# Late weights in two parts in later expert turns, and four of six low parts of the first expert on VectorE

**Profile.** How to read it: one execution, slowest core, us unless ns; L and a number is a source line. 1 busy time by engine, 2 the same in 40 slices (tenths; PEclk the granted TensorE clock), 3 DMA queues, 4 the chain that set the end, 5 groups by cost and what they waited for, 6 DMA issues and landing times. The chain is left out here.

```text
span 801.5 us, 15051 instructions
## 1 busy us (share of the span) xinstructions
PE 670.4 (84%) x5000; PEld 521.6 (65%) x5001; DVE 500.0 (62%) x1145; ACT 316.4 (39%) x544; POOL 251.3 (31%) x275
## 2 busy tenths in 40 slices
PE   1459999999999988832979999998849899999986
PEld 1246767666675756521868888887737677777764
DVE  3567798898889757253555444446435777777551
ACT  2225856557484762430122222221113444344330
POOL 2222415334142431052462000045235344442210
PEclk9868999999999998655998999999968999999996
DMA  8393101010500000002980000085010011110000
GB/s 194 99 354 111 28 1 40 0 39 13 183 1 14 15 1 14 2 13 63 346 296 20 26 26 26 26 289 176 14 40 23 25 40 39 39 40 27 27 14 13
DMA packets 50823, 55.27 MB, mean 69 GB/s; under 512 B 19264, under 2 KB 46816, under 8 KB 48992
## 3 DMA queue, kind: packets, MB, share of 16 engines
q1 hardware_dynamic: 41184, 30.86, 12.9%
q0 software_dynamic: 7200, 23.07, 8.3%
q10 hardware_dynamic: 2400, 0.84, 0.4%
HBM read 39.30 MB, written 15.47 MB: 68 GB/s over the span
## 5 line engine op out<-in xcount | busy, mean ns | idle before, releaser
L1479 DVE TENSOR_TENSOR act_rows<-act_rows,eps 128x512 f32<-128x512 f32 x38 | 26.1, 687 | 76.3 <-PE eps L1531 56.0
L1529 PE MATMUL eps<-high_w,ehT_high 128*128 x152 | 61.0, 401 | 8.5 <-issue 5.3
L852 DVE TENSOR_REDUCE qs<-ps_att 128x4 fp32r<-128x1024 f32 (+1 forms) x48 | 57.1, 1220 | 15.0 <-PE ps_att L1107 15.0
L1530 PE MATMUL eps<-low_w,ehT_high 128*128 x152 | 60.5, 398 | 0.0
L1531 PE MATMUL eps<-high_w,ehT_low 128*128 x152 | 60.4, 397 | 0.0
L1346 POOL TENSOR_TENSOR low_w<-raw_w,high_w 128x1024 fp32r<-128x1024 f32 x18 | 43.2, 2426 | 34.6 <-DMA raw_w<-in_L_ffn_expert_wv 21.3
L450 POOL TENSOR_TENSOR qk<-rope_a,rope_b 128x512 f32<-128x512 f32 x16 | 23.0, 1439 | 88.1 <-DVE rope_b L842 88.1
L604 ACT ACTIVATE probs<-ps_att 128x1024 f32<-128x1024 f32 x48 | 47.8, 1027 | 7.1 <-PE ps_att L1129 7.0
L1449 ACT ACTIVATE act_rows<-eps 128x512 f32<-128x512 f32 x38 | 22.8, 599 | 69.2 <-PE eps L1531 69.1
L1449 ACT ACT_TABLE_LOAD x8 | 10.3, 1283 | 91.9 <-PE eps L1531 91.9
L858 DVE RECIPROCAL y_rec<-ps_att 128x256 f32<-128x256 f32 x16 | 28.1, 1757 | 28.9 <-PE ps_att L1155 28.5
(11 more groups left out here) (318 smaller groups left out, 1911.9 us busy)
## 6 DMA issues: line engine op xcount, KB each, us to landing
slots<-zeros SPq DMA_DIRECT2D x1, 8576.0 KB, 28.0
high_w<-in_L_ffn_expert_wv POOLq DMA_DIRECT2D x6, 1024.0 KB, 10.1
raw_w<-in_L_ffn_expert_wv POOLq DMA_DIRECT2D x6, 1024.0 KB, 14.5
high_w<-in_L_ffn_expert_proj POOLq DMA_DIRECT2D x3, 1024.0 KB, 6.4
raw_w<-in_L_ffn_expert_proj POOLq DMA_DIRECT2D x3, 1024.0 KB, 8.6
rows<-slots SPq DMA_DIRECT2D x19, 128.0 KB, 2.0
slots<-out_rows SPq DMA_DIRECT2D x19, 128.0 KB, 1.7
ctx_in<-in_ctx SPq DMA_DIRECT2D x8, 256.0 KB, 2.9
```

The source lines that it names most:

```text
L852: nc.vector.tensor_reduce(minus, ps_att[half][:, :, :].rearrange("p b (i k) -> p b i k", k=w), AX.X, ALU.max, negate=True).then_inc(s_max[ ...
L1529: nc.tensor.matmul(to, hT_high[lane][:, cc, :], high_w[:, these], start=cc == 0, stop=False)
L1530: nc.tensor.matmul(to, hT_high[lane][:, cc, :], low_w[:, these], start=False, stop=False)
```

**Starting point.**

| | before |
|---|---|
| time, median of 3 runs | 801.08 us (798.6 to 804.91) |
| time of the profiled execution | 804.06 us |
| its span in the profile | 801.5 us |
| mean granted TensorE clock, share of full speed | 0.918 |
| TensorE busy (PE) | 670.4 us, 84% of the span |
| VectorE busy (DVE) | 500.0 us, 62% |
| ScalarE busy (ACT) | 316.4 us, 39% |
| GpSimd busy (POOL) | 251.3 us, 31% |
| attention stage | up to about 365 us |
| expert stage | about 371 to 585 us |

**Task.**

```python
# second layer: causal attention, then 4 experts, one for each row
x = x + tanh(g_ffn[0]) * L0_ffn(layernorm(x))
def _moe(x, ln_w, ln_b, router_w, expert_wv, expert_proj):   # C=256, Dff=1024, E=4
    h = _layernorm(x, ln_w, ln_b)
    expert_idx = argmax(h @ router_w, axis=-1)
    for e in range(E):
        gate_raw, value = split(h @ expert_wv[e], 2, axis=-1)
        y = gate_raw * sigmoid(gate_raw) * value @ expert_proj[e]
        out = out + where(expert_idx == e, y, 0.0)
# third and fourth layer: their weights are the "late" ones
x = x + tanh(g_xattn[1]) * L1_xattn(layernorm(x), ctx)   # q_w, k_w, gate_w, gate_b, norm_w
x = x + tanh(g_ffn[1]) * L1_ffn(layernorm(x))            # Wg, ln_scale, ln_bias, W1, b1, W2, b2
```

**Change tried.** It has two parts. In the expert stage the late weights are no longer loaded between the rows of turns 1 and 2. SyncE first does the stores of turns 0 and 1 and the row loads of turns 2 and 3, then waits until the rows of turn 3 have landed and issues the first six weights (`q`, `k`, `gate`, `ln_s`, `ln_b`, `choose`), stores turn 2, loads the rows of turn 4, waits until those have landed, issues the other weights (`up`, `up_b`, `down`, `down_b`, `norm_col`, `norm_row`, `gate_row`), and goes on with the store of turn 3 and the rows of turn 5. At the end of the attention stage VectorE makes four of the first expert's low parts (0 and 2 ahead of the second residual, 1 and 3 behind the third) instead of three, and GpSimd two (4 and 5), both behind the power of the last sequence's norm, where before one of its three stood ahead of it.

```diff
-        FIRST_ORDER, FIRST_POOL, FIRST_DVE = (0, 2, 1, 3, 4, 5), (0, 2, 4), (1, 3, 5)
+        FIRST_ORDER, FIRST_POOL, FIRST_DVE = (0, 2, 1, 3, 4, 5), (4, 5), (0, 2, 1, 3)
...
                 work(a, bias_share)
-                if s is None and e is not None:
-                    first_expert_low(FIRST_POOL[:1])
                 work(e, x2_power)
                 if s is None and e is not None:
-                    first_expert_low(FIRST_POOL[1:])
+                    first_expert_low(FIRST_POOL)
                 work(r, rope_add, 1)
...
                 if s is None and e is not None:
-                    first_expert_low(FIRST_DVE[:1])
+                    first_expert_low(FIRST_DVE[:2])
                 work(e, residual2)
...
                 work(e, residual3)
                 if s is None and e is not None:
-                    first_expert_low(FIRST_DVE[1:])
+                    first_expert_low(FIRST_DVE[2:])
...
             load(1, range(LANES))
-            for lane in range(LANES):
-                sp.wait_ge(rows_in[lane], 32)
-            g["late"]["load"](sp)
-            with sp.Fori(2, turns) as it:
+            with sp.Fori(2, 4) as it:
+                store(it - 2, range(LANES))
+                load(it, range(LANES))
+            for part in range(2):
+                for lane in range(LANES):
+                    sp.wait_ge(rows_in[lane], 16 * (4 + part))
+                g["late"]["load"](sp, part)
+                store(2 + part, range(LANES))
+                load(4 + part, range(LANES))
+            with sp.Fori(6, turns) as it:
                 store(it - 2, range(LANES))
                 load(it, range(LANES))
...
-    def load(eng):
-        for name, source in sources.items():
+    def load(eng, part):
+        for name, source in list(sources.items())[6 * part:6 + 8 * part]:
             if name == "up":
```

**After the run.** New time over old: 0.9959, so close to no change.

| | before | after |
|---|---|---|
| time, median of 20 runs | 800.99 us (797.51 to 805.64) | 798.19 us (792.89 to 802.0) |
| ratio, 95% interval | | 0.9959 (0.9940 to 0.9978) |
| time of the profiled execution | 804.06 us | 792.89 us |
| its span | 801.5 us | 791.1 us |
| TensorE busy | 670.4 us | 663.1 us |

The gain is real but small: the interval of the ratio is 1.8 to 4.8 us of 801, and the forecast was 6.9.

A forecast was written before the change was run, and what follows sets the result against it. TensorE sets the pace where the change acts, standing still where rows or VectorE come late. 801.1 - 5.3 - 1.3 = 794.5 us, put at 794.2 as a little less is lost if VectorE is not slowed in turn 2; range 790.0 to 799.0.

The forecast's parts named there:

- The small term: End of attention stage: without GpSimd's piece a tiny VectorE operation takes about 0.2 us, not 1.52; chain moves up 1.3 us.
- VectorE's additional piece: End of attention stage: VectorE's extra piece falls where it waits for TensorE's projection, and costs nothing.
- The large term: End of turn 1: 4.03 us wait for turn 2's rows plus 2.4 us of lower clock, 6.4 together; 5.3 us gained.
- The rest of 1.1 us: End of turn 1: a short wait for VectorE, slowed by GpSimd's low parts, remains; about the 1.10 us between turns 0 and 1.
- The risk of the other side: Second part's small transfers hold SyncE, rows of two later turns come late: 806.2 us; slower by over 1% given 0.05.

The follow-up runs named there:

- GpSimd kept clear: Changed kernel, with GpSimd waiting before low parts of expert 1 and expert 2's up weights until VectorE split the rows: 796.22 us, ratio to before 0.9892; again 798.45 us, 0.9936.

**Why the prediction was wrong.**

The prediction was 794.2 us, 6.9 less than before; measured were 798.19 us against 800.99, ratio 0.9959 (0.9940 to 0.9978), a gain of 1.8 to 4.8 us. The direction was right and so were the two places where time was gained; the larger of its two terms was mis-sized.

**The small term, 1.3 us at the end of the attention stage, was right.** The forecast was that one low part less on GpSimd would let a small VectorE operation run at its own speed and move the chain of power, norm, router and scatter up. That operation took 0.17 us after and 1.52 before, and the way from the first high part to the issue of the first expert rows fell from 30.28 to 28.93 us. In five profiles with the new split it was 28.92 to 28.94, in three with the old one 30.25 to 30.31. VectorE's additional piece was hidden, as forecast.

**The large term, 5.3 us for the gap ahead of turn 2, was the step that failed: it was worth 2.9 us.** The forecast added the 4.03 us in which TensorE waited for the rows of turn 2 to 2.4 us of lower clock behind it, and kept 1.1 us as a rest. What was measured, from the first turned rows of the expert stage to the first down product of turn 2: 65.60, 64.56 and 64.53 us in three executions with the late weights ahead of turn 2's rows (two of the unchanged kernel and one with only the low parts split anew), mean 64.9; 62.55 and 61.40 in two with the change, mean 62.0.

The term was read from one execution in which TensorE happened to reach the gap early. Cut at the first down product of turn 1, the stretch behind the cut, which holds the gap, took 26.15 us in that execution and 21.70 and 21.93 in the other two; with the change it took 20.34 and 20.36. So the gap was worth 5.8 us in the execution that was read, close to the 5.3 of the forecast, but 1.4 and 1.6 in the others, 2.9 on average. The stretch ahead of the cut was the reverse: 39.45 us in the execution that was read, 42.86 and 42.60 in the others, 42.21 and 41.04 with the change. The forecast of 5.3 us amounts to 60.3 for the whole stretch (65.60 less 5.3). Two things make up the 2.4 us between 5.3 and 2.9:

- About 0.7 us: the execution that the forecast read was the slowest of the three on that stretch (65.60 against a mean of 64.9), and above all its wait of 4.03 us was no fixed cost. In the two others it was 0.28 and 0.32 us. With the late weights ahead of them the rows came 46.1 to 46.7 us behind the first ones in each, and TensorE waited for as long as it happened to be early. In a second execution of the unchanged kernel it had lost time itself already: 2.77 us of waiting for VectorE ahead of turn 1, then work at a granted clock of 0.50, of the two levels the 1.2 GHz one. The late rows hid that loss.
- About 1.7 us, the main cause: with the rows there in time, the next limit showed. GpSimd's low parts of expert 1 run while VectorE splits the rows of turn 1, and hold it up. The unchanged kernel lost time to this too, as the 2.77 us show, and its late rows hid it; the forecast had read the one execution in which it cost only 1.10 us, and expected no more than that. With the change one cast of 128x256 took 5.76 us, and TensorE waited 1.69 us ahead of turn 1 and 1.32 us ahead of its second lane, none of it hidden by anything. With GpSimd made to wait until the rows were split, the same cast took 0.29 us, the second wait was gone and the stretch took 60.05 and 59.82 us. The 60.3 of the forecast is thus what the change reaches with this hold-up taken away, and not before.

With the change GpSimd also begins these low parts earlier, 17.2 and 16.1 us behind the first turned rows, where it had been 19.9 to 20.7 with the late weights beside its fetches. That this made the hold-up larger is not shown: ahead of the cut the mean is 41.6 us with the change and 41.6 in the three executions without it. What the change did was to leave that loss with nothing to hide it. The rest of 1.1 us that the forecast kept was put at the end of turn 1; there TensorE waited only 0.59 us, as it did with GpSimd kept clear, and the loss stood at the end of turn 0. These are means of three and two profiles, and ahead of the cut single ones lie up to 3.4 us apart.

Whether GpSimd holds up VectorE goes in these traces with what VectorE reads. Beside GpSimd's low parts from 406.10 to 415.56 us of the changed kernel the VectorE products that read from PSUM took 0.69 us as ever, while the cast from SBUF to SBUF between turns 0 and 1 waited for GpSimd. The Trainium skill, GPSIMD Engine Reference, section Specifications, has GpSimd's SBUF interfaces shared with VectorE, with contention for VectorE's instructions in a two-port mode or with two SBUF inputs. This case's traces agree for the subtraction of two SBUF tensors, which went from 0.42 to 2.47 us in the lane before the held cast. The cast has one SBUF input and went from 0.29 to 5.76 us, which agrees if it runs in such a mode; no run here shows the mode.

**The risk of the other side did not come.** The forecast's way to a slower kernel was that the second part of the late weights would hold SyncE for so long that later rows come late. In the quiet turns its loads were issued in 4.3 us, and no rows were waited for.

The two terms as measured, 2.9 and 1.3 us, make 4.2, within the interval of 1.8 to 4.8 for the whole kernel. Moving the late weights alone gave a ratio of 0.9923 (0.9894 to 0.9952), the new split of the low parts alone 0.9977 (0.9943 to 1.0011): the first half carries the gain, the other is too small to show in the time. What stays open is how much of the 2 us that GpSimd takes in turns 0 and 1 the whole kernel could get back: beside the changed kernel in the same rounds the kernel with GpSimd kept clear had 0.9936 against 0.9943, which does not tell them apart. In the profiles 1.4 us of the 2 were lost again in the last block of the expert stage, whose down product ran at a granted clock of 0.50 with GpSimd kept clear and of 1.00 in the changed kernel; the unchanged kernel had 0.50 there as well, and what decides it is not known.

**What to carry to other kernels.**

A wait at a join is as long as one side was early, so it is no sum to be had whole: ask when the other side would have come without it, and read a second profile before such a wait is entered at its full size. When such a wait goes, losses ahead of it that it had hidden come to light, here those from the work of an engine off the critical path; look for them in the executions in which the wait was short. And a stretch between two fixed points of the program shows an effect of 1 or 2 us that the time of the whole kernel, with its runs 8 us apart, does not.

**What the hardware showed unexpectedly.**

A VectorE cast of 128x256 between SBUF tensors, 0.29 us alone, took 5.76 and 5.46 us while GpSimd issued two pairs of fetches and made low parts: it was not slowed a little but held until GpSimd's run of work was over (402.36 against 402.19 us in the first). Beside low parts alone it got in sooner, after 1.38 us in the kernel before. The same late weights that SyncE needed 26 us to issue beside 6 MB of GpSimd's fetches (377.96 to 404.01) took 6.8 us to issue in turns without fetches; one load of 2 KB in small pieces alone went from 10.34 to 0.80 us.
